# Routed experts in units of 128 rows instead of 256

**Trace summary.** One profiled execution on the slowest core, in us unless ns is written; L12 is line 12 of the kernel. 1 busy time (PEld: TensorE's weight loads), 2 busy tenths in 40 slices (PEclk: granted clock), 3 DMA queues, 4 the chain that ended last, 5 costly groups with the idle time before them and its releaser, 6 DMA issues.

```text
span 1071.9 us, 34247 instructions
## 1 busy us (share of the span) xinstructions
PE 913.2 (85%) x12814; PEld 691.6 (65%) x12815; DVE 669.2 (62%) x1521; ACT 511.9 (48%) x844; POOL 185.7 (17%) x207
## 2 busy tenths in 40 slices
PE   3899999997998776996997999999779999999900
PEld 2799999994443232445786666676458888888800
DVE  3477776557546997997654666666735555555533
ACT  2233333335446995886555555565334444444300
POOL 1000000000000000000000244333663333333300
PEclk9899999998998999998999999999889999999955
DMA  9500000000000000000013233222242323223189
GB/s 214 139 0 0 0 0 3 0 1 2 0 1 0 1 0 0 1 0 1 2 40 114 77 115 92 81 81 81 79 114 70 102 83 99 80 86 101 50 190 280
DMA packets 42483, 63.71 MB, mean 59 GB/s; under 512 B 5422, under 2 KB 30403, under 8 KB 42438
## 3 DMA queue, kind: packets, MB, share of 16 engines
q1 hardware_dynamic: 34390, 42.32, 16.0%
q0 software_dynamic: 8048, 20.75, 5.2%
HBM read 38.12 MB, written 27.60 MB: 61 GB/s over the span
## 4 chain that ended last, share of the span: by engine, by line
PE 70%; DVE 7%; issue 7%; DMA 6%; ACT 5%; SPq 3%; POOL 1%; DVEq 1%; ACTq 0%; POOLq 0%
PE ps L591 10%; PE ps L842 10%; PE ps L859 9%; PE ps L514 9%; PE ps L530 8%; PE ps L617 6%; PE ps L675 4%; PE ps L769 3%; PE ps L733 3%; DMA xn<-in_x 2%; DVE maxes L1324 2%; DMA big<-pairs 2%; SPq L380 2%; PE ps L828 2%; DVE big L1344 2%
## 5 line engine op out<-in xcount | busy, mean ns | idle before, releaser
L591 PE MATMUL ps<-xh,wt_h 128*128 (+1 forms) x288 | 112.4, 390 | 29.6 <-DVE maxes L1324 22.2
L591 PE MATMUL ps<-xh,wt_l 128*128 (+1 forms) x288 | 112.0, 389 | 0.0
L842 PE MATMUL ps<-xl,big 128*128 128x256 f16 x936 | 110.7, 275 | 1.1 <-issue 0.7
L591 PE MATMUL ps<-xl,wt_h 128*128 (+1 forms) x288 | 111.6, 388 | 0.0
L1324 DVE TENSOR_REDUCE maxes<-big x72 | 87.7, 1220 | 35.5 <-ACT big L954 28.7
L859 PE MATMUL ps<-big,xl 128*128 x936 | 108.4, 273 | 0.0
L514 PEld LDWEIGHTS ps<-big 128*128 128x128 f16 x3072 | 95.0, 99 | 17.2 <-issue 17.2
L514 PE MATMUL ps<-big 128*128 128x64 f16 x3072 | 102.8, 194 | 3.4 <-issue 3.4
L530 PE MATMUL ps<-big 128*128 128x64 f16 x3072 | 102.9, 195 | 0.0
L473 POOL DMA_INDIRECT pairs<-tmp,wt_l x78 | 77.0, 987 | 145.2 <-DVE wt_l L1621 132.1
L842 PEld LDWEIGHTS ps<-xl,big 128*128 x936 | 89.8, 99 | 14.8 <-issue 2.8
(11 more groups left out here) (242 smaller groups left out, 1804.9 us busy)
## 6 DMA issues: line engine op xcount, KB each, us to landing
xh<-rows SPq DMA_DIRECT2D x39, 274.0 KB, 3.0
tmp<-in_L_ffn_rw SPq DMA_DIRECT2D x16, 512.0 KB, 4.2
big<-pairs SPq DMA_DIRECT2D x16, 512.0 KB, 17.4
out<-xn SPq DMA_DIRECT2D x16, 256.0 KB, 7.3
xn<-in_x SPq DMA_DIRECT2D x2, 1792.0 KB, 21.5
rows<-wt_l POOLq DMA_DIRECT2D x1, 1918.0 KB, 9.0
pairs<-tmp,wt_l POOLq DMA_INDIRECT x78, 2.9
big<-in_L_cond_Wx SPq DMA_DIRECT2D x1, 1024.0 KB, 8.0
```

What stands on the lines that cost most here:

```text
L591: mm = pe.matmul(o, w[:, piece, k * P:(k + 1) * P], r[x][:, k, :, :], start=n == 0, stop=n == 5)
L842: mm = pe.matmul(ps[:, 2 * (u % 2) + ht // 2, (ht % 2) * UROWS:(ht % 2 + 1) * UROWS], big16[:, ds(e * EXP + low * 1024 + k * H1 + ht * P, P)],
```

**Old kernel.**

| what | value |
|---|---|
| time, median of 3 runs | 1074.12 us (1072.07 to 1074.66) |
| span of the profiled execution (its only time on record) | 1071.9 us |
| TensorE matmul busy | 913.2 us, 85% |
| VectorE busy | 669.2 us, 62% |
| ScalarE busy | 511.9 us, 48% |
| GpSimd busy | 185.7 us, 17% |
| DMA moved | 63.71 MB, mean 59 GB/s |
| up matmuls of the units (L842) | 936, 110.7 us busy |
| down matmuls of the units (L859) | 936, 108.4 us busy |

**Computes.**

```python
def _L1_ffn_ref(hidden, router_w, router_b, sw1, sb1, sw2, sb2, rw1, rb1, rw2, rb2):
    ...
    router_logits = flat @ router_w + router_b
    router_probs = jax.nn.softmax(router_logits, axis=-1)
    topk_probs, topk_idx = jax.lax.top_k(router_probs, TOP_K)      # 2 of 8
    weights = jnp.zeros_like(router_probs).at[jnp.arange(T)[:, None], topk_idx].add(topk_probs)
    sh = jax.nn.gelu(flat @ sw1 + sb1, approximate=False)
    shared_out = (sh @ sw2 + sb2) / N_SHARED
    h1 = jax.nn.gelu(jnp.einsum('td,edh->teh', flat, rw1) + rb1[None], approximate=False)   # 256 -> 512
    expert_out = jnp.einsum('teh,ehd->ted', h1, rw2) + rb2[None]                            # 512 -> 256
    mixed = jnp.einsum('ted,te->td', expert_out, weights)
    return (shared_out + mixed).reshape(b, s, d)

def reference(x, ...):
    x = x + _L0_ffn_ref(_L0_cond_ref(x, ...), ...)      # LSTM, then a quantized gated FFN
    x = x + _L1_ffn_ref(_L1_cond_ref(x, ...), ...)      # tanh RNN, then the experts above
    return x
```

**Patch.** Units have 128 rows, in one half instead of two; the formula for the number of units gives 71 instead of 39. The buffers keep their number (four for rows and results, two for transposes, hidden values and PSUM banks); each is half as large. A unit has 4 transposes instead of 8, 24 up matmuls with 128 moving columns instead of 256, 12 down matmuls instead of 24 of the same shape, one scatter instead of two.

```diff
@@ -48,7 +48,7 @@
 REGION = T * N
 TOP_K = 2
-HALVES = 2
+HALVES = 1
 UROWS = HALVES * P
 
 UNITS = T * N * TOP_K // UROWS + E - 1
@@ -273,7 +273,7 @@
-        TABLE_STEPS = 17
+        TABLE_STEPS = 15 + HALVES
@@ -858,7 +858,7 @@
                             at = hp * H + ht * UROWS + h * P
                             mm = pe.matmul(ps[:, 6 + u % 2, h * D:(h + 1) * D], h1r[u % 2][:, at:at + P],
                                            big16[:, ds(e * EXP + 2048 + wp * 1024 + ht * D, D)],
-                                           start=n == 0, stop=n >= 22, skip_group_check=True)
+                                           start=n == 0, stop=n >= 11 * HALVES, skip_group_check=True)
@@ -1097,7 +1097,7 @@
-                act.activation(xrt[u % 2], ps[:, 4 + u % 2, :].bitcast(F16), ACT.Copy).then_inc(u_xt, 1)
+                act.activation(xrt[u % 2], ps[:, 4 + u % 2, :].bitcast(F16)[:, 0:XT], ACT.Copy).then_inc(u_xt, 1)
@@ -1600,7 +1600,7 @@
                     n = 2 * i + b
-                    cols = slice(b * 512, (b + 1) * 512)
+                    cols = slice(b * 2 * UROWS, (b + 1) * 2 * UROWS)
                     dve.wait_ge(u_gelu, n + 1)
```

**Estimate beforehand.** The ring of four row buffers was taken to bound the units: at 3.9 us each, 71 take 278 us, 52 more than 226, less 2 to 4 us given back at the ends. Forecast 1122 us, range 1093 to 1148.

**After the run.** Run time went up by 10.5%.

The changed kernel takes 1187.42 us (median of 4 runs, 1186.5 to 1189.22) against 1073.76 us of the kernel before: ratio 1.105, 95% interval 1.1028 to 1.1072, 113.7 us slower. The profiled execution has a span of 1186.3 us against 1071.9 us, 114.4 us more. All of it lies in the units: from the first transposes to the last scaling it takes 784.7 to 1131.5 = 346.8 us, before 786.0 to 1016.4 = 230.4 us, so 116.4 us more; 1.3 us are given back ahead of it and 0.7 us behind it. The scalings (L1618) of 71 units start between 794.9 and 1131.5, so a unit takes 336.6 / 70 = 4.81 us, where the forecast had 3.9.

What follows compares the result with a forecast made beforehand.

Steps and rivals of the forecast that it cites:

- a ring of four row buffers: In the units, the load of unit i+4 waits for unit i's result: two units take 7.85 us, one 3.9.
- TensorE's own work in a smaller unit: Transposes about 0.3 us, 24 up matmuls about 1.5, 12 down matmuls 1.35: 3.15 us; 71 units take 224 us against 226.
- the register reads cost about as much as the sooner landing of a smaller load gives back: Reads of the expert's number, in front of a waiting TensorE, may add as much as a sooner landing load saves; no size.
- the change ends faster if TensorE never waits for a load: Half-sized load lands early enough (L near 3.2 us): 71 units take 224 us, time about 1069 us; chance of faster 0.06.

**Why the prediction was right in direction and wrong in size.**

It said slower, 1122 us with a range from 1093 to 1148, because a ring of four row buffers would hold a unit at 3.9 us; measured were 1187.4 us, 4.81 us a unit.

The main cause of the slowdown is the register work in TensorE's instruction stream, which the forecast's sum left out: it set the register reads off against a sooner landing load and did not name the arithmetic. Each unit loads its expert's number into a register and computes the weights' addresses between the matmuls. With these addresses fixed when the kernel is built (expert 0's weights for every unit, so no register load and no arithmetic on TensorE), and nothing else changed, the 128-row kernel took 1112.6 us: 74.9 of the 113.7 us were gone. Putting back the register load alone, unused, gave 1132.3 us: counted in this order the load costs 19.7 us, the arithmetic 55.2 us. In units of 256 rows the same edit gained 4.1 us only.

Two rivals can be read from the traces. That addresses in registers, or the other experts' weights, slow the matmuls themselves: no, since in the changed kernel itself, with both, a group of up matmuls took 1.53 us instead of 2.28 where the instruction stream had got ahead of the array. That the clock did it: its granted level fell ten times between 800 and 1130 us of the changed kernel, and with fixed addresses not at all from 800 to 1050 us, but a turn of four units with such a fall took 20.1 us in the median and one without 19.1, which over the seven turns with falls makes some 6 us.

**That TensorE's own work in a smaller unit is 3.15 us: the step that failed.** It was a sum over matmuls alone: transposes, 24 up matmuls at the 60 to 70 ns of a transpose with as many columns, down matmuls. On the array this was even a little high: with fixed addresses and eight buffers TensorE was busy without a gap and took 2.87 us a unit, the up matmuls 1.50 us, (1.50 - 0.219) / 23 = 56 ns each. The Trainium skill, in "TensorE: Matmul & The Clock Gate", section "Wait — 56ns, not 53.3ns?", has 55 to 56 ns for back-to-back matmuls of 128 columns at the higher clock; the trace agrees. But the unit as coded took about 4.45 us where no loop turned and no load was late (848.96 to 853.37 is 4.41, the two after it 4.55 and 4.48). Of the difference of about 1.6 us, 0.98 lies between the start of the up and the start of the down matmuls (2.32 us against 1.34), and 0.58 between transposes and up matmuls (0.80 against 0.22). In the first stand the 16 register operations; in the second the end of a register load of 306 ns and the operations behind it, 151 ns for the longest. The 16 start over 2.0 us in either size of unit, and over the same 2.0 us where the array had work in store and did its matmuls in 1.53 us. So the instruction stream takes 2.32 us for the up matmuls of a unit, and the longer of stream and array shows: with 256 columns (109 ns a matmul, 2.62 us for the 24) the array is longer, up to 2.81 us with the operations and 2.78 without; with 128 columns (56 ns, 1.34 us) the stream is. The Trainium skill, in "Advanced Engine Details and Errata", section "Sequencer Loop", says that a sequencer pushes engine instructions into a queue, starts control instructions in its own code, and can read and queue other engine instructions meanwhile. The trace agrees where the array still had work queued; where it had none, the matmuls came no faster than the operations between them.

**That the register reads cost about as much as the sooner landing of a smaller load gives back: too small, and only half of the matter.** The loads landed sooner, in 2.1 us instead of 3.0. The register load cost 19.7 us, and the arithmetic on the addresses, nearly three times that, was not named at all. Its rows stood in the trace of before: 16 operations a unit at the up matmuls, over 2.0 us, and 49 loads of 308 ns.

**That the ring of four row buffers, not TensorE, sets the pace at (L + W) / 2 = 3.9 us: right as a mechanism, but hidden in this kernel.** L is the way from the end of a unit's down matmuls to the landing of the load that takes its buffer, W TensorE's work in a unit. In the changed kernel the waits for a row load add up to 6.5 us, and eight buffers gained 21 us, about 11 of them by fewer turns of the loop. The instruction stream had made the unit so long (4.81 us) that a load on its way for 4.0 us was mostly there in time. Where the register work was taken away, the ring held the kernel: two units in 7.6 us, 1112.6 us in all, within the range, and eight buffers then gave another 64.3 us, down to 1048.2 us. That the 3.9 us came so near to these 3.8 was partly luck. L was 4.5 us there against 4.6 to 4.7 in the forecast, but the load landed 0.9 us sooner than forecast and VectorE began the scaling 0.9 us later, behind the split of the next unit and a register read of its own. The two costs do not add: each hides part of the other. Removing the ring alone gains 21 us, the register work alone 74.9 us, both 139.2 us.

**That the change ends faster if TensorE never waits for a load (1069 us): not this way.** With eight buffers it never did, and the time was 1166.4 us. Without ring and register work, though, the smaller units took 1048.2 us, 21 us less than that: 71 units of 2.87 us are 204 us, where 3.15 us each had made 224 and the 39 larger units of 5.69 us make 222.

**What to carry to other kernels.**

Halving the work of an instruction does not halve what its queue does to issue it: before making units smaller, list per unit the register loads, address operations and loop turns of the engine that sets the pace, and compare them with its new, shorter instructions (here 2.0 us from the first to the last of 16 register operations, beside 1.34 us of matmuls). Take the time from start to start: the 46 ns on record for each would add up to 0.74 us and seem to fit beneath the matmuls. Look for these rows by the source lines of the matmuls; a page of busy times does not count them. Divide the look-ahead of each ring by the new pace as well, and expect that removing one of two such limits shows only part of the gain (here 21 or 74.9 us of 139.2).

**What the runs showed of the hardware that was not expected.**

- A register operation between TensorE's matmuls took 46 ns on record, but 16 of them took 2.0 us from the first start to the last, with matmuls of 128 and of 256 columns. A register load from SBUF took 306 ns in the median (up to 651), a compare-and-branch of the loop 208 ns in the median. The Trainium skill, in "Advanced Engine Details and Errata", section "Control Flow Timing", has about 108 ns for a compare-and-branch. Here the least was 76 and the median 208; the measured figures count for this kernel. A turn of the loop, with the one register load more that stands in it, cost about 1.2 us of TensorE's time: 2.26 us from down matmuls to transposes instead of 1.33, and 1.11 us from there to the up matmuls instead of 0.80.
- The granted clock fell to its lower level (1.2 GHz) ten times between 800 and 1130 us of the changed kernel, whose TensorE was 85% busy over the units, but stayed at 1.00 from 800 to 1050 us in the one with fixed addresses and four buffers, which was 78% busy (195.86 of 250 us) and waited up to 2.0 us for a load. Ahead of one such fall TensorE had waited 0.99 us for a load and 0.67 us for its instruction stream:

```profile
906.36 0.39 PE L828 MATMUL ps<-ident,xh 128*128 128x128 f16 x4 [0.99 <-DMA xh<-rows]
907.42 2.46 PE L842 MATMUL ps<-xl,big 128*128 128x128 f16 x24 [0.67 <-issue]
909.78 2.74 PE L859 MATMUL ps<-big,xl 128*128 x12
912.31 0.48 PE L828 MATMUL ps<-ident,xh 128*128 128x128 f16 x4
912.63 1.53 PE L842 MATMUL ps<-xl,big 128*128 128x128 f16 x24
```

  At 909.78 to 912.30 the granted clock was 0.50, and the down matmuls took 2.74 us instead of 1.50. In that time the instruction stream got ahead, and the next up matmuls took 1.53 us instead of 2.28. With eight buffers the whole loss came back so: two units with a fall took 9.27 us (860.58 to 869.85), two at the same place in the loop without one 9.23 (897.51 to 906.74). With four buffers it did not, since the units behind a fall were short enough for the ring to hold them: all ten waits for a load between 800 and 1130 us stand behind a fall. What made the clock fall in one kernel and not in the other was not tried.
